# Relation layer of a two-layer graph kernel: block offsets, squares, denominator and bf16 casts move from VectorE to ScalarE

## The chip, the cores and the metric

The program runs on one core of one Trainium2 chip. The metric is the device time of one execution in microseconds (us), the median over several runs. In the profile PE is TensorE, DVE is VectorE, ACT is ScalarE, POOL is GpSimd and SP is SyncE; a "q" behind an engine's name (DVEq) is that engine's sequencer.

## The reference, cut to what matters

There are 6250 nodes of 16 features and 206250 edges, sorted by destination, each with a type out of 230. Layer 0 (the relation layer) sums, for each destination, messages that were scaled on a hyperbolic ball; layer 1 (the attention layer) is a softmax per destination and channel.

```python
# layer 0
msg_tan = einsum('ei,eio->eo', h_tan[src], rel_weight[etype]) + rel_emb[etype]
msg = exp_map_zero(msg_tan, c)          # tanh(s*n) * v / (s*n), n = norm of v, s = sqrt(c) = 0.1
lam = 2.0 / (1.0 - c * sum(msg * msg, axis=-1) + EPS)
wl = w * lam                            # w: one weight per destination
numer = segment_sum(wl[:, None] * msg, dst)
denom = segment_sum(wl, dst) + EPS
h_agg = project_to_ball(numer / denom[:, None], c)
# layer 1
e1, e2 = w_m * feat[src][:, :, None], w_a * feat[src][:, :, None]   # w_m, w_a = efeat @ W + b
attn = softmax of e2 over the edges of a destination
ft = segment_sum(e1 * attn, dst).sum(axis=1)
```

## The kernel before, in words

**Prologue.** TensorE multiplies every node's features with all 230 relation matrices; the results go to a table of 6250 x 230 rows of 16 floats in HBM. Nodes are sorted by in-degree and cut into groups of 128, one node a partition.

**Relation layer.** A group is worked off in one or more windows of up to `S` = 48 edges a partition. There are 50 windows, two to a turn of a hardware loop (`q` = 0 and 1, two gather buffers `gath[:, q]`). The steps of window k are these.

- `window_start(w, q)` works out where each partition's edges begin (`bst`, capped at the number of edges) and how many remain (`rem`), and raises `bst_ready`. It is called for window k+2 while window k is worked on.
- On GpSimd, `pair_block` waits for `bst_ready` and gathers the table indices of a window (`blkidx`, line 361); `table_rows` then issues one indirect DMA for each edge slot, 18 to 48 of them (`gather`, line 366), each of 128 table rows. After the first three gathers of window k GpSimd waits until all gathers of window k-1 have landed, then calls `pair_block` for window k+1, then issues the rest.
- When the gathers of window k have landed (semaphores `tg0`, `tg1`), `relation(i, q)` on VectorE squares the 128 x 768 tile, sums it to one norm a slot, has ScalarE take square root and tanh (`slot_norms`), works out the scale and the weight `lam`, multiplies the tile by it (line 1117, which raises `l0_math` and so frees the buffer for window k+2), and adds the sums to `numer` and `lamsum`.
- In each of the first 50 windows VectorE also does one chunk of the edge attributes for the next layer (`split_chunk`): it splits fp32 into three bf16 parts (a cast of 1584 columns, a subtraction, a cast of 1056, a subtraction; lines 1073 to 1080). SyncE brings the chunks in and out.

After the loop `nodes` finishes the layer for all groups but two (line 1172 raises `h2_early`), GpSimd scatters the new features to HBM (line 425), and the last two windows and groups follow.

**Attention layer.** 50 more windows; GpSimd gathers, TensorE, VectorE and ScalarE work together.

What sets the order is each engine's own program order and the semaphores named above.

Of the kernel before, what the change touches and what calls it, by code (L numbers as in the profile page):

```python
# [10 lines left out]
ALU = mybir.AluOpType  # L11
ACT = mybir.ActivationFunctionType
AX = mybir.AxisListType
ds = bass.ds
# [50 lines left out]
def build(nc, x, src, dst, efeat, etype, relw, loopw, relemb, wmsg, bmsg, wattn, battn, out, scratch):  # L65
# [3 lines left out]
    with ctx:  # L69
# [57 lines left out]
        numer = stage[0:GP, 0:(GC + 1) * D].rearrange("p (c d) -> p c d", d=D)  # L127
        tbl = (at(0, RO, GP), at(RO, RO, GP), stage[0:GP, (GC + 1) * D:(GC + 1) * D + RO])
# [5 lines left out]
        sl = work[0:GP, S * D:S * D + 6 * S].rearrange("p (j s) -> p j s", s=S)  # L134
        macc = work[0:GP, 0:BLK * IO].rearrange("p (s c) -> p s c", c=IO)

        def col256(j, n=1):
# [13 lines left out]
        lamsum = sb("lamsum", [GP, GC + 1])  # L151
# [27 lines left out]
        bstf = sb("bstf", [GP, 2])  # L179
        bst = sb("bst", [GP, 2], I32)  # L180
# [3 lines left out]
        valid = sb("valid", [GP, 2, S])  # L184
# [5 lines left out]
        lsum = sb("lsum", [GP, 1])  # L190
        nsum = sb("nsum", [GP, D])
# [18 lines left out]
                 "bst_ready blk_in tg0 tg1 l0_math n2_ready th_ready hnorm hnorm_out h2_early h2_ready h2_out "  # L210
# [448 lines left out]
        def _(act):  # L659
# [55 lines left out]
            def slot_norms(k):  # L715
# [9 lines left out]

            with act.Fori(0, rest) as i:
                for q in range(2):
                    slot_norms(2 * i + q)
            node_norms(0, GE, 0)
            for q in range(2):  # L730
                slot_norms(rest * 2 + q)
# [74 lines left out]
        def _(dve):  # L806
# [12 lines left out]
            V.memset(lamsum[:], 0.0)  # L819
# [170 lines left out]
            V.memset(numer, 0.0)  # L990
# [66 lines left out]
            def window_start(w, q, done):  # L1057
                g, _ = window(dve, w)
                n = tabs[0:GP, ds(w, 1)]
                V.scalar_tensor_tensor(bstf[:, q:q + 1], n, float(S), start[:, ds(g, 1)], ALU.mult, ALU.add)  # L1060
                V.scalar_tensor_tensor(rem[:, q:q + 1], n, -float(S), deg[:, ds(g, 1)], ALU.mult, ALU.add)
                V.drain()
                V.tensor_scalar(bst[:, q:q + 1], bstf[:, q:q + 1], float(E), None, ALU.min)
                V.drain().then_inc(done, 1)


            cum = [dve.alloc_register("cumV0"), dve.alloc_register("cumV1")]
            for r in cum:
                dve.reg_mov(r, 0)
# [12 lines left out]

            window_start(0, 0, m["bst_ready"])
            window_start(1, 1, m["bst_ready"])
# [3 lines left out]
            V.memset(ef6[:, :, :, KE - 1:KE], 0.0)  # L1088
            def relation(i, q):
                k = 2 * i + q  # L1090
                G = gath[:, q, :, :]
                g, ns = window_slots(dve, k)
                dve.reg_add(cum[q], cum[q], ns)
                V.tensor_scalar(valid[:, q, :], iotaf[:, 0:S], rem[:, q:q + 1], None, ALU.is_lt)
                V.drain()
                dve.wait_ge(m["blk_in"], 16 * k + 16)
                dve.sem_inc(m["passed"], 1)
                window_start(k + 2, q, m["bst_ready"])
                dve.wait_ge(tgath[q], dve.snap(cum[q]) * 16)
# [3 lines left out]
                dve.wait_ge(m["th_ready"], k + 1)  # L1103
                ts(sl[:, 2, :], sl[:, 2, :], SQC, None, ALU.mult)
                V.reciprocal(sl[:, 4, :], sl[:, 2, :])
                V.drain()
                tt(sl[:, 3, :], sl[:, 3, :], sl[:, 4, :], ALU.mult)
                tt(sl[:, 4, :], sl[:, 3, :], sl[:, 3, :], ALU.mult)
                tt(sl[:, 4, :], sl[:, 4, :], sl[:, 0, :], ALU.mult)
                ts(sl[:, 4, :], sl[:, 4, :], -CURV, 1.0, ALU.mult, ALU.add)  # L1110
                ts(sl[:, 4, :], sl[:, 4, :], EPS, 0.5, ALU.add, ALU.mult)
                V.reciprocal(sl[:, 5, :], sl[:, 4, :])
# [244 lines left out]
```

## Time and profile before

| | us |
|---|---|
| timed runs (3), median | 5789.7 |
| lowest, highest | 5782.48, 5790.03 |
| profiled execution, its own time (span) | 6186.3 |
| of it, first index gather to last table gather (relation loop) | 2387 |
| of it, attention layer | about 3324 |
| POOL busy, share of the span | 4127.4, 67% |
| DVE busy, share of the span | 3377.7, 55% |

The profiled execution is one execution that is recorded row by row. It took 396.6 us more than the median of the timed runs, so a stretch in it isn't one to one a stretch of the timed runs. Busy time doesn't count register, branch and wait instructions; the idle time in front of an instruction is put down to what ended it.

### The profile page before, as it was taken

The page shows a single profiled execution, that of the slowest core. Times are in us where ns is not written, and L with a number is a line of the kernel's source. Part 1 is how long each engine was busy: PE and PEld are TensorE (multiplying, and loading weights), DVE is VectorE, ACT ScalarE, POOL GpSimd, SP SyncE. Part 2 cuts the span into 40 slices and gives each one's busy share as a digit, 9 for nine tenths or more (in the row PEclk, how much of TensorE's full clock was granted, in tenths as well). Part 3 has the DMA queues.
Part 4 walks back from the last instruction along what each step waited for, and adds up shares of the span by engine and source line. Part 5 has one row for each costly group of instructions (what it writes and reads, how often), then busy time and mean ns, then how long its engine had stood idle before and what let it go on. Part 6 is the DMA issues. An engine that isn't in the chain of part 4 may idle for free.

```text
span 6186.3 us, 57752 instructions
## 1 busy us (share of the span) xinstructions
PE 2771.2 (45%) x13599; PEld 1922.8 (31%) x13600; DVE 3377.7 (55%) x4115; ACT 1391.2 (22%) x1710; POOL 4127.4 (67%) x3718
## 2 busy tenths in 40 slices
PE   4620000000000000002777877787877777777777
PEld 1100000000000000001555555555555555555555
DVE  5222222221222212133777787878888878878776
ACT  5620000000000000001333332333323322322222
POOL 4456667666767776656666677767777767777761
PEclk9999999999999999999888888888898889888888
DMA  6931111111111111111111111111111111110100
GB/s 205 354 120 34 34 34 29 32 31 23 35 23 25 34 21 24 23 30 27 24 29 29 28 21 29 21 29 21 29 21 21 21 29 21 21 21 21 21 15 16
DMA packets 172707, 250.79 MB, mean 41 GB/s; under 512 B 69718, under 2 KB 126565, under 8 KB 166150
## 3 DMA queue, kind: packets, MB, share of 16 engines
q0 software_dynamic: 126352, 99.98, 9.2%
q1 hardware_dynamic: 45764, 147.97, 6.7%
q10 hardware_dynamic: 562, 2.52, 0.2%
q8 instruction: 10, 0.16, 0.0%
q14 instruction: 19, 0.15, 0.0%
HBM read 112.63 MB, written 136.62 MB: 40 GB/s over the span
## 4 chain that ended last, share of the span: by engine, by line
issue 23%; DVEq 21%; PE 21%; DVE 16%; POOL 9%; another core or an unknown queue 3%; DMA 2%; SPq 2%; ACT 1%; POOLq 1%; ACTq 0%
POOL gath L366 9%; PE psS L595 8%; PE psS L600 7%; DVEq L1300 6%; PE psW L589 5%; DVE stage L1259 4%; DVEq L1266 3%; DVE stage L1303 3%; SPq L268 2%; DVE arena L1259 1%; DVE work L829 1%; DVEq L1259 1%; DVEq L830 1%; DMA table<-stage 1%
## 5 line engine op out<-in xcount | busy, mean ns | idle before, releaser
L366 POOL DMA_INDIRECT gath<-h_dram,hidx x1695 | 2070.2, 1221 | 899.1 <-issue 569.0
L366 POOL DMA_INDIRECT gath<-table,blkidx x1648 | 1615.8, 980 | 530.2 <-issue 522.6
L583 PE MATMUL psT<-identb,stage 128*100 128x128 bf16 x2448 | 228.6, 253 | 2573.7 <-DVEq L1215 2558.5
L600 PE MATMUL psS<-stage,ident 128*128 128x256 f32 x3390 | 943.0, 435 | 170.5 <-DVE stage L1303 168.3
L583 PEld LDWEIGHTS psT<-identb,stage 128*100 128x100 bf16 x2448 | 206.5, 152 | 2608.8 <-DVEq L1215 2511.8
L595 PE MATMUL psS<-arena,ident 128*128 128x256 f32 x3390 | 839.8, 385 | 0.5 <-issue 0.5
L600 PEld LDWEIGHTS psS<-stage,ident 128*128 128x128 f32 x3390 | 714.7, 218 | 327.1 <-DVE stage L1303 208.9
L1259 DVE TENSOR_TENSOR arena<-psW,gath 128x768 f32 (+1 forms) x565 | 523.2, 952 | 498.5 <-PE psW L589 267.3
L589 PE MATMUL psW<-wst,stage 100*128 100x256 bf16 x3390 | 577.2, 290 | 281.2 <-DVE arena L1259 135.8
L595 PEld LDWEIGHTS psS<-arena,ident 128*128 128x128 f32 x3390 | 610.5, 193 | 72.2 <-issue 0.7
L763 ACT ACTIVATE arena<-arena 128x1536 f32<-128x1536 f32 (+1 forms) x294 | 421.5, 1434 | 930.7 <-DVE arena L1290 928.6
L1259 DVE TENSOR_TENSOR stage<-psW,gath 128x768 f32 (+1 forms) x565 | 515.0, 950 | 53.2 <-remote 34.3
L1303 DVE TENSOR_TENSOR stage<-stage,arena (+1 forms) x294 | 499.2, 1698 | 31.5 <-ACT arena L763 3.8
L717 ACT ACTIVATE work<-work 128x48 f32<-128x48 f32 x50 | 12.1, 243 | 2202.1 <-DVE work L1102 1365.9
L1290 DVE TENSOR_TENSOR arena<-arena,psT 128x1536 f32 (+2 forms) x294 | 495.4, 1685 | 0.0
L589 PEld LDWEIGHTS psW<-wst,stage 100*128 100x128 bf16 x3390 | 286.1, 101 | 592.7 <-DVE arena L1259 210.5
L758 ACT ACT_TABLE_LOAD x50 | 64.2, 1283 | 1184.2 <-PE psS L603 1161.6
L1275 DVE TENSOR_TENSOR work<-work,arena 128x1536 f32<-128x1536 f32 x171 | 300.9, 1759 | 15.7
L753 ACT COPY stage<-psT 100x1024 bf16<-100x1024 bf16 x306 | 301.2, 997 | 12.9 <-PE psT L583 12.7
L1060 DVE SCALAR_TENSOR_TENSOR bstf<-tabs,info 128x1 f32 (+1 forms) x52 | 8.3, 160 | 406.6 <-issue 406.6
L361 POOL DMA_INDIRECT blkidx<-pairp,bst x50 | 49.8, 997 | 262.0 <-remote 143.2
L537 PE MATMUL psW<-stage,work 102*128 102x460 bf16 (+1 forms) x392 | 171.7, 580 | 89.7 <-ACT arena L685 44.4
(240 smaller groups left out, 2494.6 us busy)
## 6 DMA issues: line engine op xcount, KB each, us to landing
table<-arena SPq DMA_DIRECT2D x128, 460.0 KB
ef<-arena SPq DMA_DIRECT2D x50, 805.7 KB
table<-stage SPq DMA_DIRECT2D x64, 460.0 KB
gath<-h_dram,hidx POOLq DMA_INDIRECT x1695
gath<-table,blkidx POOLq DMA_INDIRECT x1648
arena<-in_edge_attr SPq DMA_DIRECT2D x50, 257.8 KB
table<-arena SPq DMA_DIRECT2D x4, 345.0 KB
info<-info_dram POOLq DMA_DIRECT2D x2, 432.0 KB, 10.6
```

The costliest lines, as they stand in the source:

```text
L366: pool.indirect_dma_start(out=gath[:, q, s, :], out_offset=None, in_=rows, in_offset=bass.IndirectOffsetOnAxis(ap=idx[:, q, s:s + 1].bitca ...
L583: last = nc.tensor.transpose(psTb[0:KE, t % 2, j, 0:GP], efs[:, 8 * t + j, :], identb[0:GP, 0:GP])
L589: last = nc.tensor.matmul(psW[0:GP, h % 2, j * IO:(j + 1) * IO], efT[:, q, h * HALF + j, 0:GP], wst[:, c0:c0 + IO], start=True, stop=True)
L595: nc.tensor.matmul(psS[0:GP, 0:IO], ident[0:GP, 0:GP], score[:, q, s, :], start=False, stop=False)
L600: nc.tensor.matmul(psS[0:GP, IO:2 * IO], ident[0:GP, 0:GP], prod[:, c0:c0 + IO], start=False, stop=False)
L753: nc.scalar.copy(efT[:, q, 8 * t:8 * t + 8, 0:GP], psTb[0:KE, t % 2, :, 0:GP]).then_inc(m["efT_sb"], 1)
L763: nc.scalar.activation(v, v, ACT.Exp).then_inc(m["exp_done"], 1)
L1259: V.tensor_tensor(dst_ap.rearrange("p s (i o) -> p s i o", o=D), psW[0:GP, s, 0:HALF * IO].rearrange("p (s i o) -> p s i o", i=D, o=D), bc ...
L1275: V.tensor_tensor(macc, macc, score[:, q, ds(b * BLK, BLK), :], ALU.max).then_inc(m["scored"], 1)
L1290: V.tensor_tensor(blk, blk, mnew.unsqueeze(1).to_broadcast([GP, n, IO]), ALU.subtract).then_inc(m["sub_done"], 1)
L1300: V.drain()
L1303: V.tensor_tensor(pr, pr, score[:, q, ds(b * BLK, n), :].rearrange("p s c -> p (s c)"), ALU.mult).then_inc(m["q_ready"], 1)
```

## The change

The diff touches the relation layer alone. Its short description names the attention layer too (TensorE's order, the release of gather buffers), but no line of the diff stands there, and TensorE, GpSimd and SyncE have the same instructions in the same order in both programs.

- `window_start` moves from VectorE to ScalarE, with the cap written as a Relu and a subtraction; `rem` is worked out by ScalarE one window at a time. It stands behind the same wait on `blk_in` as before.
- ScalarE waits for the gathers and does the squares (`sq_done`); VectorE keeps the sum and the maximum.
- ScalarE does, behind square root and tanh, the square of tanh and the affine step to the denominator, so that VectorE takes one reciprocal of 96 columns in place of two of 48 and several small operations.
- The weight is written beside the scaled messages (17 columns a slot), so that one reduction and one addition replace two of each; `lamsum` becomes a column of `sums`.
- The two casts of a chunk go to ScalarE (`chunk_parts`); the two subtractions stay on VectorE, each handed over by a semaphore (`ef_hi`, `ef_res`, `ef_mid`).

```diff
+            def window_start(w, q):
+                g, _ = window(act, w)
+                n = tabs[0:GP, ds(w, 1)]
+                nc.scalar.activation(bstf[:, q:q + 1], n, ACT.Identity, bias=start[:, ds(g, 1)], scale=float(S))
+                nc.scalar.drain()
+                nc.scalar.activation(bover[:, q:q + 1], bstf[:, q:q + 1], ACT.Relu, bias=minus_e[:], scale=1.0)
+                nc.scalar.drain()
+                nc.scalar.activation(bst[:, q:q + 1], bover[:, q:q + 1], ACT.Identity, bias=bstf[:, q:q + 1], scale=-1.0)
+                nc.scalar.drain().then_inc(m["bst_ready"], 1)
...
+            def slot_norms(i, q):
+                k = 2 * i + q
+                act.wait_ge(m["blk_in"], 16 * k + 16)
+                act.sem_inc(m["passed"], 1)
+                window_start(k + 2, q)
...
+                nc.scalar.activation(rem[:, q:q + 1], tabs[0:GP, ds(k, 1)], ACT.Identity, bias=deg[:, ds(g, 1)], scale=-float(S))
+                act.wait_ge(tgath[q], act.snap(cumt[q]) * 16)
+                act.sem_inc(m["passed"], 1)
+                nc.scalar.activation(sq, gath[:, q, :, :], ACT.Square).then_inc(m["sq_done"], 1)
                 act.wait_ge(m["n2_ready"], k + 1)
-                nc.scalar.activation(sl[:, 2, :], sl[:, 1, :], ACT.Sqrt)
+                nc.scalar.activation(s_z, s_n2, ACT.Sqrt, scale=CURV)
                 nc.scalar.drain()
-                nc.scalar.activation(sl[:, 3, :], sl[:, 2, :], ACT.Tanh, scale=SQC).then_inc(m["th_ready"], 1)
+                nc.scalar.activation(s_th, s_z, ACT.Tanh)
+                nc.scalar.drain()
+                nc.scalar.activation(s_fac, s_th, ACT.Square)
+                nc.scalar.drain()
+                nc.scalar.activation(s_half, s_fac, ACT.Identity, bias=halfone[:], scale=-0.5).then_inc(m["th_ready"], 1)
+
+            def chunk_parts(t, j):
+                act.wait_ge(m[f"efc_in{j}"], t * 16 + 16)
+                act.sem_inc(m["passed"], 1)
+                nc.scalar.copy(ef6[:, j, :, HI:MID].rearrange("p r (t d) -> p r t d", d=D),
+                               efc[:, j, :, :].unsqueeze(2).to_broadcast([PN, CHR, 3, D])).then_inc(m["ef_hi"], 1)
+                act.wait_ge(m["ef_res"], t * 2 + (j + 1))
+                act.sem_inc(m["passed"], 1)
+                nc.scalar.copy(ef6[:, j, :, MID:LO].rearrange("p r (t d) -> p r t d", d=D),
+                               efres.unsqueeze(2).to_broadcast([PN, CHR, 2, D])).then_inc(m["ef_mid"], 1)
...
             def split_chunk(t, j):
-                dve.wait_ge(m[f"efc_in{j}"], t * 16 + 16)
-                raw = efc[:, j, :, :]
-                V.tensor_copy(ef6[:, j, :, HI:MID].rearrange("p r (t d) -> p r t d", d=D),
-                              raw.unsqueeze(2).to_broadcast([PN, CHR, 3, D]))
-                V.drain()
-                tt(efres, raw, ef6[:, j, :, HI:HI + D], ALU.subtract)
-                V.tensor_copy(ef6[:, j, :, MID:LO].rearrange("p r (t d) -> p r t d", d=D),
-                              efres.unsqueeze(2).to_broadcast([PN, CHR, 2, D]))
-                V.drain()
+                dve.wait_ge(m["ef_hi"], t * 2 + (j + 1))
+                V.tensor_tensor(efres, efc[:, j, :, :], ef6[:, j, :, HI:HI + D], ALU.subtract)
+                V.drain().then_inc(m["ef_res"], 1)
+                dve.wait_ge(m["ef_mid"], t * 2 + (j + 1))
                 V.tensor_tensor(ef6[:, j, :, LO:LO + D], efres, ef6[:, j, :, MID:MID + D], ALU.subtract)
                 V.drain().then_inc(m["ef6_split"], 1)
...
             def relation(i, q):
                 k = 2 * i + q
-                G = gath[:, q, :, :]
-                g, ns = window_slots(dve, k)
-                dve.reg_add(cum[q], cum[q], ns)
-                V.tensor_scalar(valid[:, q, :], iotaf[:, 0:S], rem[:, q:q + 1], None, ALU.is_lt)
-                V.drain()
-                dve.wait_ge(m["blk_in"], 16 * k + 16)
-                dve.sem_inc(m["passed"], 1)
-                window_start(k + 2, q, m["bst_ready"])
-                dve.wait_ge(tgath[q], dve.snap(cum[q]) * 16)
-                tt(sq, G, G, ALU.mult)
-                row_sum(sl[:, 0, :], sq)
-                V.tensor_scalar(sl[:, 1, :], sl[:, 0, :], MIN_NORM, None, ALU.max).then_inc(m["n2_ready"], 1)
...
+                dve.wait_ge(m["sq_done"], k + 1)
+                row_sum(s_raw, sq)
+                V.tensor_scalar(s_n2, s_raw, MIN_NORM, None, ALU.max).then_inc(m["n2_ready"], 1)
                 dve.wait_ge(m["th_ready"], k + 1)
...
+                V.reciprocal(sl[:, 4:6, :], sl[:, 2:4, :])
+                V.drain()
+                V.scalar_tensor_tensor(scaled[:, :, D], iotaf[:, 0:S], rem[:, q:q + 1], s_lam, ALU.is_lt, ALU.mult)
+                V.tensor_tensor(s_fac, s_th, s_rz, ALU.mult)
+                V.drain()
+                tt(s_fac, s_fac, scaled[:, :, D], ALU.mult)
+                V.tensor_tensor(scaled[:, :, 0:D], gath[:, q, :, :], bc(s_fac, D), ALU.mult)
                 V.drain().then_inc(m["l0_math"], 1)
-                row_sum(nsum[:], sq.rearrange("p s d -> p d s"))
...
+                row_sum(nsum[:], scaled.rearrange("p s d -> p d s"))
+                tt(sums[:, ds(g, 1), :].rearrange("p a d -> p (a d)"),
+                   sums[:, ds(g, 1), :].rearrange("p a d -> p (a d)"), nsum[:], ALU.add)
```

The next rows are instructions in program order: line, operation, output, inputs and shape. The first place is VectorE at the start of a window's turn (`relation`, from its first instruction up to the squares); before the change this stands there (ISA rows are register work, `tabs`, `info` and `rem` hold the window plan).

```order
L1094 TENSOR_SCALAR valid<-iotaf,rem 128x48
L1096 ISA
L231 ISA
L231 TENSOR_LOAD stage
L231 ISA x2
L1060 ISA x2
L1060 SCALAR_TENSOR_TENSOR bstf<-tabs,info 128x1
L1061 ISA
L1061 SCALAR_TENSOR_TENSOR rem<-tabs,info 128x1
L1063 TENSOR_SCALAR bst<-bstf 128x1
L1099 ISA
L829 TENSOR_TENSOR work<-gath 128x768
```

On VectorE, the whole arithmetic of a window's turn is this after the change (from the sum of squares to the sum of the scaled messages).

```order
L1130 TENSOR_LOAD stage
L1130 ISA x2
L1131 REGISTER_ALU
L881 TENSOR_REDUCE work<-work 128x48
L1133 TENSOR_SCALAR work<-work 128x48
L1135 RECIPROCAL work<-work 128x96
L1137 SCALAR_TENSOR_TENSOR work<-iotaf,rem,work 128x48
L1138 TENSOR_TENSOR work<-work 128x48
L885 TENSOR_TENSOR work<-work 128x48
L1141 TENSOR_TENSOR work<-gath,work 128x48x16
L881 TENSOR_REDUCE nsum<-work 128x17
```

The block offsets (`bst`) and the squares have left VectorE. The second place is ScalarE in the same turn, from the offsets of the window after next to the end of the denominator, after the change; before, only two table loads, the square root and the tanh stood in the turn.

```order
L726 ACTIVATE bst<-bover,bstf 128x1
L237 ISA
L237 TENSOR_LOAD stage
L237 ISA x2
L739 ISA
L740 ISA
L740 REGISTER_ALU
L740 ACTIVATE rem<-tabs,info 128x1
L741 ISA
L743 ACTIVATE work<-gath 128x768
L744 REGISTER_ALU
L745 ACT_TABLE_LOAD
```

The squares stand behind the offsets, and there are still two table loads a turn. The third place is the chunk of edge attributes at the end of the turn: VectorE before, and then ScalarE after the change.

```order
L1071 ISA
L1073 CAST arena<-arena 125x33x48
L829 TENSOR_TENSOR arena<-arena 125x528
L1077 CAST arena<-arena 125x33x32
L1080 TENSOR_TENSOR arena<-arena 125x33x16
```

```order
L777 REGISTER_ALU
L776 UNCONDITIONAL_BRANCH
L754 ISA
L756 CAST arena<-arena 125x33x48
L760 CAST arena<-arena 125x33x32
L775 UNCONDITIONAL_BRANCH
```

The casts have moved; on VectorE the two subtractions remain.

## Rows read from the trace of the kernel before

**Rows 1.** Stretches: length; PE, PEld, DVE, ACT, POOL busy; PE clock; DMA share; GB/s.

```profile
355.00:2742.00 2387.00, 0.00 (x0) 0.00 (x0) 562.40 (x1262) 146.70 (x193) 1665.58 (x1698) 1.00 0.13 29
2742.00:2862.00 120.00, 5.29 (x44) 4.82 (x45) 49.58 (x131) 14.33 (x32) 54.74 (x56) 1.00 0.07 16
2862.00:6186.30 3324.30, 2566.19 (x13021) 1865.91 (x13019) 2630.27 (x2561) 1016.42 (x1271) 2269.10 (x1842) 0.88 0.11 23
```

**Rows 2.** Groups of POOL in the relation loop: count, busy, mean ns, idle, its releasers.

```profile
L366 POOL DMA_INDIRECT gath<-table,blkidx x1648 | 1615.8, 980 | 530.2 <-issue 522.6 <-DVEq L1118 4.1 <-DMA blkidx<-pairp,bst 3.2
```

**Rows 3.** Waits of POOL in the relation loop: total us, times, longest.

```profile
POOL gath L366 <- issue: 522.6, 1643, 5.8
POOL blkidx L361 <- remote: 143.2, 16, 14.2
POOL blkidx L361 <- DVEq L1064: 38.5, 4, 11.3
```

**Rows 4.** Timeline of POOL and DVE near 2610 us: start, duration, idle before it.

```profile
2604.47 0.94 POOL L366 DMA_INDIRECT gath<-table,blkidx  x1 [0.30 <-issue]
2608.81 0.16 DVE L1060 SCALAR_TENSOR_TENSOR bstf<-tabs,info 128x1 f32 x1 [10.87 <-issue]
2611.61 0.15 DVE L1063 TENSOR_SCALAR bst<-bstf 128x1 int32<-128x1 f32 x1 [1.24 <-issue]
2613.08 0.94 POOL L361 DMA_INDIRECT blkidx<-pairp,bst  x1 [7.67 <-remote]
```

**Rows 5.** Timeline of POOL and DVE in one window, 1604 to 1629 us.

```profile
1604.83 0.16 DVE L1060 SCALAR_TENSOR_TENSOR bstf<-tabs,info 128x1 f32 x1 [2.01 <-issue]
1605.19 0.15 DVE L1063 TENSOR_SCALAR bst<-bstf 128x1 int32<-128x1 f32 x1
...
1613.03 0.96 DVE L829 TENSOR_TENSOR work<-gath 128x768 f32<-128x768 f32 x1 [7.68 <-DMA gath<-table,blkidx]
1613.09 1.71 POOL L366 DMA_INDIRECT gath<-table,blkidx  x1 [0.30 <-issue]
...
1621.34 1.21 POOL L366 DMA_INDIRECT gath<-table,blkidx  x1 [0.30 <-issue]
1622.86 0.94 POOL L366 DMA_INDIRECT gath<-table,blkidx  x1 [0.30 <-issue]
...
1624.10 1.30 POOL L366 DMA_INDIRECT gath<-table,blkidx  x1 [0.30 <-issue]
1624.33 1.01 DVE L1073 CAST arena<-arena 125x1584 bf16<-125x1584 f32 x1 [0.51 <-issue]
...
1625.71 1.29 POOL L366 DMA_INDIRECT gath<-table,blkidx  x1 [0.30 <-issue]
...
1627.30 1.21 POOL L366 DMA_INDIRECT gath<-table,blkidx  x1 [0.30 <-issue]
```

**Rows 6.** Groups of DVE in the relation loop: count, busy us, mean ns, idle.

```profile
L1073 DVE CAST arena<-arena 125x1584 bf16<-125x1584 f32 x50 | 52.2, 1044 | 237.1 <-issue 237.1
L829 DVE TENSOR_TENSOR work<-gath 128x768 f32<-128x768 f32 x48 | 46.1, 961 | 195.6 <-DMA gath<-table,blkidx 116.3 <-issue 79.3
L1117 DVE TENSOR_TENSOR work<-gath,work 128x768 f32<-128x768 f32 x48 | 46.0, 958 | 34.4 <-issue 33.0
L1077 DVE CAST arena<-arena 125x1056 bf16<-125x1056 f32 x50 | 36.8, 737 | 35.2 <-issue 33.8
```

**Rows 7.** Groups of ACT from 355 us on, by shape: count, busy us, mean ns.

```profile
L763 ACT ACTIVATE arena<-arena 128x1536 f32<-128x1536 f32 x271 | 402.1, 1484 | 895.6 <-DVE arena L1290 893.6 <-issue 2.0
L719 ACT ACT_TABLE_LOAD x50 | 64.2, 1283 | 2.6
L740 ACT ACTIVATE ebstf<-tabs,info 128x1 f32 x50 | 14.7, 295 | 47.7 <-issue 47.7
```

**Rows 8.** Waits of POOL between the loop and the attention layer.

```profile
POOL h_dram L425 <- DVEq L1172: 33.7, 1, 33.7
POOL blkidx L407 <- ACTq L749: 12.7, 2, 12.4
```

More of the change, by code:

```diff
@@ L126, in build @@
         relW6 = stage[0:KT, 9240:9240 + (RO + D) // 2].bitcast(BF16)
-        numer = stage[0:GP, 0:(GC + 1) * D].rearrange("p (c d) -> p c d", d=D)
-        tbl = (at(0, RO, GP), at(RO, RO, GP), stage[0:GP, (GC + 1) * D:(GC + 1) * D + RO])
+        sums = stage[0:GP, 0:(GC + 1) * (D + 1)].rearrange("p (c d) -> p c d", d=D + 1)
+        numer, lamsum = sums[:, :, 0:D], sums[:, :, D]
+        tbl = (at(0, RO, GP), at(RO, RO, GP), stage[0:GP, (GC + 1) * (D + 1):(GC + 1) * (D + 1) + RO])
         work = sb("work", [128, BLK * IO + 10 * IO])
@@ L133, in build @@
         sq = work[0:GP, 0:S * D].rearrange("p (s d) -> p s d", d=D)
-        sl = work[0:GP, S * D:S * D + 6 * S].rearrange("p (j s) -> p j s", s=S)
+        sl = work[0:GP, S * D:S * D + 8 * S].rearrange("p (j s) -> p j s", s=S)
+        s_raw, s_n2, s_z, s_half, s_rz, s_lam, s_th, s_fac = (sl[:, j, :] for j in range(8))
+        scaled = work[0:GP, S * D + 8 * S:S * D + 8 * S + S * (D + 1)].rearrange("p (s d) -> p s d", d=D + 1)
         macc = work[0:GP, 0:BLK * IO].rearrange("p (s c) -> p s c", c=IO)
@@ L209, in build @@
                  "passed tab_ready wraw_in wsplit win_iota loop_n loop_t "
-                 "bst_ready blk_in tg0 tg1 l0_math n2_ready th_ready hnorm hnorm_out h2_early h2_ready h2_out "
+                 "bst_ready blk_in tg0 tg1 l0_math sq_done n2_ready th_ready ef_hi ef_res ef_mid hnorm hnorm_out h2_early h2_ready h2_out "
                  "scored start_ready src_in0 src_in1 ef_in idx_ready valid_in mold_ready m0_ready "
@@ L714, in _ @@
             pairs = rest + 1
-            def slot_norms(k):
+            start, deg = info[:, :, 2 * D], info[:, :, 2 * D + 1]
+            def window_start(w, q):
[7 more added lines that the diff above has]
+                nc.scalar.drain().then_inc(m["bst_ready"], 1)
@@ new lines, in _ @@
+            cumt = [act.alloc_register("cumA0"), act.alloc_register("cumA1")]
+            for r in cumt:
+                act.reg_mov(r, 0)
+            def slot_norms(i, q):
[3 more added lines that the diff above has]
+                window_start(k + 2, q)
+                g, ns = window_slots(act, k)
+                act.reg_add(cumt[q], cumt[q], ns)
+                nc.scalar.activation(rem[:, q:q + 1], tabs[0:GP, ds(k, 1)], ACT.Identity, bias=deg[:, ds(g, 1)], scale=-float(S))
+                act.wait_ge(tgath[q], act.snap(cumt[q]) * 16)
+                act.sem_inc(m["passed"], 1)
+                nc.scalar.activation(sq, gath[:, q, :, :], ACT.Square).then_inc(m["sq_done"], 1)
@@ L724, in node_norms @@
                     nc.scalar.activation(nrm[:, 1, a:b], nrm[:, 0, a:b], ACT.Sqrt).then_inc(m["hnorm_out"], 1)
+            for w in range(2):
+                window_start(w, w)
+            for j in range(TR):
+                act.wait_ge(m[f"tbl_out{j}"], 16 * (4 * TU + 8 * (j < 1)))
             with act.Fori(0, rest) as i:
                 for q in range(2):
-                    slot_norms(2 * i + q)
+                    slot_norms(i, q)
+                    with act.If(i < ECH // 2):
+                        with act.If(i > 0):
+                            act.wait_ge(m[f"ef6_out{q}"], i * 16)
+                            act.sem_inc(m["passed"], 1)
+                        chunk_parts(i, q)
+            with act.If(rest < ECH // 2):
+                for q in range(2):
+                    act.wait_ge(m[f"ef6_out{q}"], 16 * (ECH // 2 - 1))
+                    act.sem_inc(m["passed"], 1)
+                    chunk_parts(ECH // 2 - 1, q)
             node_norms(0, GE, 0)
             for q in range(2):
-                slot_norms(rest * 2 + q)
+                slot_norms(rest, q)
             node_norms(GE, GC, 3)
@@ L989, in _ @@
             V.memset(tabtmp, 0)
-            V.memset(numer, 0.0)
+            V.memset(sums, 0.0)
             dve.wait_ge(m["deg_T"], 1)
@@ L1109, in relation @@
[L1109 to L1112, printed above, removed]
-                V.drain()
-                tt(sl[:, 5, :], sl[:, 5, :], valid[:, q, :], ALU.mult)
-                row_sum(lsum[:], sl[:, 5, :])
-                tt(sl[:, 3, :], sl[:, 3, :], sl[:, 5, :], ALU.mult)
-                V.tensor_tensor(sq, G, bc(sl[:, 3, :], D), ALU.mult)
@@ L1118, in relation @@
[L1118 to L1123 removed]
+                g = dve.value_load(tabgn[:, ds(k, 1)], min_val=0, max_val=GC * GSTEP + GSTEP - 1) // GSTEP
```

30 lines of the change are left out of this document (5 added, 25 removed).

## The prediction

> **What bounds the kernel now.** I read the stretches first [rows 1]. The change lies in the relation loop, 2387 us of the 6186.3 us span. There GpSimd is busy for 1666 us, VectorE for 562 and ScalarE for 147. GpSimd's rows are 1648 table gathers with a mean of 980 ns [rows 2], and 50 index gathers. The usual gap behind a gather is 0.30 us, and a gather that nothing disturbs takes 0.94 [rows 5], so the loop can't be shorter than 1698 x 1.245 = 2114 us. The other 273 us are what the change can reach. They are of two kinds.
>
> First, long gathers: (980 - 940) ns x 1648 = 66 us [rows 2]. Second, waits [rows 3]. The index gather waits 143.2 us in 16 windows for something the view calls remote and 38.5 us in 4 for VectorE's sequencer at the drain of `window_start`. The gathers' "issue" time is 522.6 us, about 20 more than the usual gaps (1648 x 0.305). With a few small waits this second kind comes to 273 - 66 = some 205 us.
>
> What is the remote wait? In [rows 4] GpSimd ends its third gather at 2605.4 and resumes at 2613.08. VectorE writes `bst` at 2611.61, and its drain follows. So it is `bst_ready`: VectorE is late with the offsets. It is late because its rows stand far apart: from `bstf` to `bst` it takes 2.80 us in [rows 4], and 0.36 us for the same rows in [rows 5]. Long stretches of VectorE's turn run at such a slow pace, one instruction, register work included, every 0.70 us: it needs a whole window for its turn.
>
> **Are these 205 us in the timed runs?** This decides most of the size. The profiled execution is 396.6 us above the median of 5789.7, so the timed runs must save that much somewhere. If the slow pace were in them as well, all 396.6 us would have to come out of the attention layer (the prologue is only 355 us, and VectorE's pace there is the fast one): 3324 - 397 = 2927 us, with VectorE, which is busy for 2630 us there [rows 1], at 90%. If the pace belongs to the recorded execution, some 205 of the 396.6 are explained where they are seen, and the attention layer has to give only 190. I take the second as the likelier, and let the first be a rival.
>
> **The change part by part.**
>
> *Squares and casts.* Why are gathers long? [Rows 5] show it: 1.71 us under the squares, 1.21 just behind the start of the multiplication at line 1117, 1.30 under the first cast, 1.29 under the first subtraction and the second cast, 1.21 under the last subtraction; under the reduction that follows line 1117, 0.94. I laid every long gather of the loop against VectorE's rows of over 0.3 us above it, and shared its surplus over 0.945 us among them by overlap (reductions and reciprocals left out, since gathers under them alone aren't long). Squares: 14.3 us over 48 rows. First cast 14.5, second cast 7.0, over 50 each. Line 1117: 13.5 (0.28 a row). The subtractions: 4.7 and 9.0 (0.09 and 0.18 a row). Together 63 of the 66 us. The first three leave VectorE: 14.3 + 14.5 + 7.0 = 36 us. The rest, 27 us, stays, since the multiplication and both subtractions stay.
>
> Bounds: in the window of [rows 5] the surpluses are 0.77 + 0.27 + 0.36 + 0.35 + 0.27 = 2.0 us, of which 0.77 + 0.36 + 0.35 = 1.48 go; 50 such windows would give 74 us. Below, the two subtractions, now apart, may each meet a gather as often as the last one does now, (0.18 - 0.09) x 50 = 4.5 us back, and line 1117 too; I take 25 us as the low end. I take 36, since it is measured over the whole loop.
>
> No ScalarE row shows a long gather under it: gathers under table loads and activations alone stay at 0.94. But no ScalarE row of 768 columns or more runs in this loop, so that Square and copies do no harm is bounded from both sides: 0, or the same as VectorE's, 36 us, which would take back the whole. I take 0.
>
> The Trainium skill's page "SBUF — State Buffer" (section "Who interferes with whom") says that only VectorE and GpSimd share a port pair, that casts and operations with two SBUF inputs can hold it, that reductions never contend and that ScalarE waits for nobody; the trace agrees as to which rows lengthen a gather. It also says that the loser blocks for the whole instruction; the trace shows 0.28 to 0.30 us for a square or a first cast, not 1.
>
> *Offsets on ScalarE.* Three activations of some 0.295 us [rows 7] with drains, and register loads. They wait for the same `blk_in`, issued one window earlier. What hides them is the window itself: ScalarE's turn is three offsets and `rem` at 0.295 (1.2 us); squares and casts by columns, from 1484 ns for 1536 [rows 7], 0.74, 1.53 and 1.02 (a little more with the fixed part); two table loads of 1.283 [rows 7]; four small activations of 0.25; VectorE's reduction and maximum between (1.2), one subtraction (0.7); register work of 2 to 3. That is 13 to 15 us. The shortest window is 18 gathers and an index gather, 19 x 1.245 = 24 us. So GpSimd isn't kept waiting, and the price is 0. Queued behind ScalarE's wait for the gathers are the squares, the norms and the casts, for which VectorE waits, and behind its wait on VectorE's subtraction the next window's offsets; all are within the turn.
>
> *Denominator and sums.* About nine small VectorE rows a window go, and the reciprocal and the last reduction grow (96 columns for 48; 17 x 48 elements for 16 x 48). All this lies under GpSimd's gathers; 0. If the cover were gone, the chain from landing to sums would be 1 to 2 us shorter a window.
>
> *Chunk hand-overs.* SyncE sends a chunk out after the last subtraction, and nobody waits for it inside the loop before a whole turn later; 0.
>
> *After the loop* (120 us, [rows 1]) the scatters wait for `nodes`, and VectorE's chain is fed by the last windows. With VectorE at its fast pace the new features are ready before the last gather, so 0; at the slow pace up to 46 us (GpSimd's waits of 33.7 us before line 425 and 12.4 before line 407 [rows 8]).
>
> **Sum.** For the timed runs 5789.7 - 36 = 5754 us. For a profiled execution 6186.3 - 36 - 205 = 5945, and down to 5899 with the 46 us: VectorE keeps less than half of its rows a turn, so even at the slow pace it is done within a window.
>
> **The rivals.**
>
> *The slow pace is real (0.17).* Then the waits go in the timed runs too: 5789.7 - 36 - 205 = 5549, with the 46 us 5503; at half the price 5651. For it: the pace is in the trace, and it makes GpSimd wait. Against: the 396.6 us above.
>
> *A port that blocks whole instructions (0.03).* If each removed row kept GpSimd off for its full length, 52.2 + 36.8 + 46.1 = 135 us would go [rows 6]: 5655. Against: the gathers under them are longer by a third of that at most, by their means. This is what the rule of the Trainium skill's page "SBUF — State Buffer" on the blocked loser would make of it.
>
> *No change (0.15).* The rows that stay catch what the others leave. If line 1117 and both subtractions came to 0.45 us each, 8 + 13 + 18 = 39 us would come back, or ScalarE's rows hurt as VectorE's did: 5790.
>
> *Slower (0.11): ScalarE's turn outgrows a window.* The offsets now stand in ScalarE's queue behind the casts of the window before, which wait for VectorE's subtraction. If ScalarE fell into the slow pace, its 45 or so instructions would take 32 us and the waits 8 more. The loss is the sum of max(0, T - 1.245 (n + 1)) over 50 windows with n from 18 to 48, 33 on average: 13 us at T = 32, 40 at 36, 97 at 40. So from T = 36 us the change loses; at 40 the time is 5790 - 36 + 97 = 5851. Against: T is 13 to 15 by the rows, and ScalarE's rows in this loop show no such pace, though they are few.
>
> **How the numbers follow.** The forecast has the remaining 0.54, with its own range of 5716 to 5765 by the bounds above. A measurement of this kernel can tell about 0.2%, 12 us, from no change. Faster by more than that: 0.54 + 0.17 + 0.03 = 0.74; within it 0.15; slower 0.11. The range of 8 in 10 reaches down to 5600, which takes in the port rival and the half-priced pace and leaves out 0.09, and up to 5793, which leaves out the 0.11: together no more than 0.20.
>
> **What would show it.** In the profile after: the mean of the table gather falls from 980 to about 960 ns, with long gathers left under the multiplication and the subtractions alone; the index gather's waits of 143.2 and 38.5 us fall below 30; the relation loop goes from 2387 to some 2150 us; the attention layer stays within 1%. I am wrong if the mean stays at 980, if new waits before the index gather end at ScalarE's sequencer, or if the timed gain is several times what the gathers give back, which would mean that the waits were in the timed runs.

## The result, and the profile after

The changed kernel takes 5719.7 us (median of 4 runs, 5717.77 to 5723.61); the kernel before, timed with it, 5786.1 (4 runs, 5778.27 to 5790.03). The ratio is 0.9886, 95% interval 0.9874 to 0.9898: 66 us faster, where 36 were forecast. The time lies in the range given.

The profiled execution of the changed kernel has a span of 5717.1 us. Its stretches (that between the two is left out), cut where the last table gather of the relation loop ends and where the attention layer's gathers begin (columns as in [rows 1]):

```profile
356.20:2502.50 2146.30, 0.00 (x0) 0.00 (x0) 358.51 (x585) 407.26 (x648) 1626.73 (x1698) 1.00 0.15 32
...
2573.90:5717.10 3143.20, 2523.64 (x13048) 1859.80 (x13046) 2630.95 (x2561) 1019.98 (x1275) 2227.80 (x1845) 0.87 0.11 25
```

The loop takes 2146 us; "some 2150" was forecast. The table gather (answers [rows 2]; busy us, mean ns, idle before it):

```profile
L368 POOL DMA_INDIRECT gath<-table,blkidx x1648 | 1579.3, 958 | 504.6 <-issue 501.6
```

958 ns, where 960 was forecast. The index gather's waits up to the end of the loop (answers [rows 3]; total us, times, longest):

```profile
POOL blkidx L363 <- DMA table<-arena: 70.6, 1, 70.6
POOL blkidx L363 <- issue: 14.9, 49, 0.3
```

The index gather waits once, for the table before the loop begins, and else only the usual 0.3 us a time. ScalarE's new rows in the loop (the groups that took the place of [rows 6]):

```profile
L756 ACT CAST arena<-arena 125x1584 bf16<-125x1584 f32 x50 | 75.6, 1512 | 14.9 <-DMA arena<-in_edge_attr 9.2
...
L743 ACT ACTIVATE work<-gath 128x768 f32<-128x768 f32 x50 | 42.1, 842 | 1389.0 <-DMA gath<-table,blkidx 1389.0
```

One window of it, timeline of POOL, ACT and DVE (start, duration; answers [rows 5]):

```profile
1527.29 1.51 ACT L756 CAST arena<-arena 125x1584 bf16<-125x1584 f32 x1
1527.39 0.95 POOL L368 DMA_INDIRECT gath<-table,blkidx  x1 [0.31 <-issue]
...
1528.64 0.95 POOL L368 DMA_INDIRECT gath<-table,blkidx  x1 [0.30 <-issue]
1528.81 0.96 DVE L1141 TENSOR_TENSOR work<-gath,work 128x768 f32<-128x768 f32 x1
...
1532.24 0.71 DVE L1117 TENSOR_TENSOR arena<-arena 125x528 f32<-125x528 f32 x1 [0.41 <-issue]
1532.39 1.38 POOL L368 DMA_INDIRECT gath<-table,blkidx  x1 [0.30 <-issue]
...
1534.07 0.95 POOL L368 DMA_INDIRECT gath<-table,blkidx  x1 [0.30 <-issue]
1534.19 0.71 DVE L1120 TENSOR_TENSOR arena<-arena 125x528 bf16<-125x528 f32 x1 [1.25 <-ACT arena L760]
```

Two things are to be seen. ScalarE's rows don't lengthen the gathers that start under them: the first cast runs across two starts, and both gathers take 0.95. In the whole loop 35 of its 49 squares of this shape and all 100 casts run across a start; 185 gathers start under them, and none of these takes over 1.00 us. And of the three VectorE instructions that stay, the multiplication and the second subtraction, begun 0.17 and 0.12 us *after* a gather's start, do no harm, while the first subtraction, begun 0.15 us *before* one, lengthens it to 1.38.

So far the loop, the gather's mean and the waits stand where they were forecast; and yet the gain is nearly double. The figure of comparison must then be wrong: the loop of 2387 us [rows 1].

### The profile page after: what moved, and what is told of

It reads as the page before. It is cut to its first block, busy times and chain, and to the rows that moved or that the text cites. A ratio compares the mean times of both kernels' runs of the same rounds, so it can differ in the third digit from the quotient of the medians.

```text
span 5717.1 us, 57545 instructions
## 1 busy us (share of the span) xinstructions
PE 2725.2 (48%) x13599; PEld 1913.8 (33%) x13600; DVE 3138.9 (55%) x3359; ACT 1651.2 (29%) x2166; POOL 4044.6 (71%) x3718
## 4 chain that ended last, share of the span: by engine, by line
POOL 28%; PE 23%; issue 16%; DVEq 14%; DVE 12%; DMA 2%; SPq 2%; POOLq 1%; ACT 1%; ACTq 0%
POOL gath L368 27%; PE psS L597 11%; PE psS L602 7%; DVEq L1322 7%; DVE stage L1281 4%; PE psW L591 4%; DVE stage L1325 3%; DVEq L1288 2%; SPq L270 2%; DVEq L1281 1%; DVEq L1237 1%; DVEq L1250 1%; POOL h_dram L427 1%; DVE work L885 1%; DMA table<-stage 1%
## 5 line engine op out<-in xcount | busy, mean ns | idle before, releaser
L368 POOL DMA_INDIRECT gath<-h_dram,hidx x1695 | 2035.5, 1201 | 764.6 <-issue 562.6
L368 POOL DMA_INDIRECT gath<-table,blkidx x1648 | 1579.3, 958 | 504.6 <-issue 501.6
L602 PE MATMUL psS<-stage,ident 128*128 128x256 f32 x3390 | 924.7, 428 | 180.5 <-DVE stage L1325 180.1
L881 DVE TENSOR_REDUCE work<-work 128x48 f32<-128x768 f32 x50 | 47.6, 953 | 1529.7 <-ACT work L743 1529.7
L597 PE MATMUL psS<-arena,ident 128*128 128x256 f32 x3390 | 826.3, 380 | 0.5 <-issue 0.5
L602 PEld LDWEIGHTS psS<-stage,ident 128*128 128x128 f32 x3390 | 701.8, 215 | 332.4 <-DVE stage L1325 224.2
L1281 DVE TENSOR_TENSOR stage<-psW,gath 128x768 f32 (+1 forms) x565 | 513.7, 948 | 14.8 <-issue 14.8
L743 ACT ACTIVATE work<-gath 128x768 f32<-128x768 f32 x50 | 42.1, 842 | 1389.0 <-DMA gath<-table,blkidx 1389.0
L634 PE MATMUL psS<-efraw,ident 128*128 128x512 f32 x100 | 102.5, 1128 | 183.7 <-DVEq L1250 183.7
## 6 DMA issues: line engine op xcount, KB each, us to landing
info<-info_dram POOLq DMA_DIRECT2D x2, 432.0 KB, 10.8
```

Of the source, the lines that this page charges most:

```text
L368: pool.indirect_dma_start(out=gath[:, q, s, :], out_offset=None, in_=rows, in_offset=bass.IndirectOffsetOnAxis(ap=idx[:, q, s:s + 1].bitca ...
L597: nc.tensor.matmul(psS[0:GP, 0:IO], ident[0:GP, 0:GP], score[:, q, s, :], start=False, stop=False)
L602: nc.tensor.matmul(psS[0:GP, IO:2 * IO], ident[0:GP, 0:GP], prod[:, c0:c0 + IO], start=False, stop=False)
L1281: V.tensor_tensor(dst_ap.rearrange("p s (i o) -> p s i o", o=D), psW[0:GP, s, 0:HALF * IO].rearrange("p (s i o) -> p s i o", i=D, o=D), bc ...
```

## The experiments

Two questions. First, where do the 66 us come from: **theory P**, all from gather lengths, the waits at the 0.70-us pace ([rows 3], [rows 4]) being a matter of the one recorded execution; against **theory L**, partly from those waits, which would then be in the timed runs too. The four kernels of this part were run beside 15 runs of the kernel before (median 5776.5).

**1. The kernel before, recorded once more.** No edit.

> The kernel before once more, unchanged, to record it a second time. Theory P (all of the 66 us lie in the lengths of the table gathers, and the slow pace of VectorE belonged to the one recorded execution): the span comes near the timed 5786 us, the index gathers' waits sum to under 15 us, and the gathers' surplus over 0.945 us sums to about 100 us (2.0 us a window, as in the window at 1604 to 1629 us shown ahead of the prediction), not 66. Theory L (the slow pace is in the timed runs in part; ports give 36 us and the end of the waits for late block offsets gives 30): the waits for the offsets come again with at least 30 us, and the surplus stays near 66 us.

5775.4 us, span 5773.7. Its stretches, gather group, waits of the index gather, and one window:

```profile
355.00:2571.30 2216.30, 0.00 (x0) 0.00 (x0) 589.53 (x1327) 150.24 (x199) 1696.75 (x1698) 0.50 0.14 31
...
2642.50:5773.70 3131.20, 2513.50 (x13047) 1853.91 (x13046) 2628.38 (x2561) 1019.50 (x1275) 2309.32 (x1845) 0.87 0.12 25
```

```profile
L366 POOL DMA_INDIRECT gath<-table,blkidx x1648 | 1649.5, 1001 | 504.5 <-issue 501.3 <-DMA blkidx<-pairp,bst 3.1
```

```profile
POOL blkidx L361 <- DVEq L1064: 69.7, 1, 69.7
POOL blkidx L361 <- issue: 14.9, 49, 0.3
```

```profile
1516.09 0.96 DVE L829 TENSOR_TENSOR work<-gath 128x768 f32<-128x768 f32 x1 [26.37 <-DMA gath<-table,blkidx]
1516.20 1.67 POOL L366 DMA_INDIRECT gath<-table,blkidx  x1 [0.30 <-issue]
...
1523.84 0.96 DVE L1117 TENSOR_TENSOR work<-gath,work 128x768 f32<-128x768 f32 x1
1524.41 1.20 POOL L366 DMA_INDIRECT gath<-table,blkidx  x1 [0.30 <-issue]
...
1527.17 1.28 POOL L366 DMA_INDIRECT gath<-table,blkidx  x1 [0.30 <-issue]
1527.37 1.01 DVE L1073 CAST arena<-arena 125x1584 bf16<-125x1584 f32 x1 [0.51 <-issue]
1528.46 0.71 DVE L829 TENSOR_TENSOR arena<-arena 125x528 f32<-125x528 f32 x1
1528.76 1.30 POOL L366 DMA_INDIRECT gath<-table,blkidx  x1 [0.30 <-issue]
1529.24 0.73 DVE L1077 CAST arena<-arena 125x1056 bf16<-125x1056 f32 x1
1530.04 0.71 DVE L1080 TENSOR_TENSOR arena<-arena 125x528 bf16<-125x528 f32 x1
1530.36 1.21 POOL L366 DMA_INDIRECT gath<-table,blkidx  x1 [0.30 <-issue]
```

The waits for late offsets are gone with nothing changed (the 69.7 us are the one wait before the loop begins), and the loop is 171 us shorter than in [rows 1]. The execution of 6186.3 us was an odd one. But the gathers are *longer* in the ordinary one: 1001 ns against 980 [rows 2]. Added up over the loop's 1698 gathers, the time over 0.945 us is 94.7 us here and 63.7 in the execution that was priced; GpSimd's idle time is 519 us here and 721 there. Theory P holds, and L falls.

**2 to 4. One part of the change at a time**, from the kernel before. Squares alone:

```diff
+                act.wait_ge(tgath[q], act.snap(cumt[q]) * 16)
+                nc.scalar.activation(sqa, gath[:, q, :, :], ACT.Square).then_inc(m["sq_done"], 1)
...
-                tt(sq, G, G, ALU.mult)
+                dve.wait_ge(m["sq_done"], k + 1)
```

> The kernel before with the squares alone on ScalarE. Theory P: the squares cost 0.77 us of gather length in each of 50 windows, so up to 38 us go, less what the later operations of the window, which now meet the gathers at another phase, give or take (15 us either way): 5740 to 5765. Theory L: 14 us go, 5772.

Casts alone (`chunk_parts` on ScalarE, both subtractions left):

```diff
-                V.tensor_copy(ef6[:, j, :, HI:MID].rearrange("p r (t d) -> p r t d", d=D),
...
+                dve.wait_ge(m["ef_hi"], t * 2 + (j + 1))
...
+                        chunk_parts(i, q)
```

> The kernel before with the two bf16 casts alone on ScalarE. Theory P: 0.36 + 0.35 us a window go, 36 us, less what the two subtractions then meet (up to 20): 5750 to 5770. Theory L: 21 us go for the ports, and VectorE's turn is hardly shorter in instructions: 5765.

Offsets alone (`window_start` on ScalarE by three activations):

```diff
-                window_start(k + 2, q, m["bst_ready"])
...
+                act.wait_ge(m["blk_in"], 16 * k + 16)
+                window_start(k + 2, q)
```

> The kernel before with the block offsets alone on ScalarE (the rest of a window's arithmetic, and the number of edges left, stay on VectorE). Theory P: no long operation moves, so within 0.2% of before; a few us either way through the phase of the later operations. Theory L: the offsets are no longer behind VectorE's turn, so the 30 us of late offsets go: 5756.

| kernel | ratio to before (95%) | us against before | loop, us | gathers over 0.945 us, sum |
|---|---|---|---|---|
| before, recorded again | | | 2216 | 94.7 |
| squares alone | 0.9937 (0.9924 to 0.9951) | -38.6 | 2179 | 58.0 |
| casts alone | 0.9949 (0.9936 to 0.9963) | -30.3 | 2177 | 55.4 |
| offsets alone | 0.9996 (0.9987 to 1.0005) | -2.4 | 2217 | 95.6 |
| the change (against its own 5786.1) | 0.9886 (0.9874 to 0.9898) | -66.4 | 2146 | 23.2 |

GpSimd's idle time in the loop is 519 us in each of these; only gather lengths differ. Squares and casts make the gain, the offsets nothing. The casts shorten their loop by 39 us and the timed runs by 30: what follows the loop took 9 us longer in that recording (3212 us for 3203).

Both kernels came out a little under the times expected (5737.9 us for 5740 to 5765, 5746.3 for 5750 to 5770), since rows that stayed on VectorE gave back as well. Shared out by overlap as in the prediction, the multiplication falls from 11.4 to 2.9 us when the squares leave, and the two subtractions fall from 19.6 to 7.0 when the casts leave, while the other rows that stay rise by some 3 us in either kernel. So a row's price isn't fixed.

**The second question: why does one square cost 0.62 us a row here, and one multiplication 0.23, or 0.00 after?** In these traces it hangs on where the instruction begins against GpSimd's row of gathers, one each 1.25 us. Over the 49 or 50 windows of the recording of experiment 1: squares begin 1.10 us after a gather's start (median), run 0.82 us past the next start, and that gather is 0.62 us longer on average; the multiplication runs 0.39 past, 0.23 longer; the changed kernel's multiplication begins 0.18 us after a start, 0.00. **Theory T**: an instruction with two SBUF inputs costs what is left of it when a gather starts, less 0.1 to 0.2 us, and nothing where it begins after the start. **Theory E**: the price is the engine's; what runs on VectorE pays. A pause on VectorE, a reciprocal in a buffer of its own, tells them apart, as it moves nothing to another engine. These four were run beside 9 runs of the kernel before (median 5776.6).

**5. The kernel before with a pause ahead of the squares.**

```diff
+                V.reciprocal(pause[:, 0:24], pause[:, 48:72])
+                V.drain()
                 tt(sq, G, G, ALU.mult)
```

> The kernel before, with all its work on VectorE, and one addition: a reciprocal of 24 columns on VectorE between the landing of the window's rows and the squares, some 0.36 us. Theory T (timing: a two-input VectorE instruction lengthens only the gather whose row starts while it runs, by what is left of it; one begun after the gather's start costs nothing): the squares begin 1.03 to 1.23 us after a gather's start now and the next gather starts at 1.25; with the pause they begin 0.14 to 0.35 us inside the next. The squares' surplus falls from 30 us to 0 to 3, the multiplication's from 11 us to about 0 as the grid moves, casts and subtractions keep 45 to 52 of theirs; the kernel takes 35 to 48 us less than before, about 5735, without one instruction moved. Theory E (engine: what the squares cost is paid wherever they run on VectorE, and only moving them off pays): surplus of the squares still about 30 us, time equal to before within 6 us.

5741.3 us, ratio 0.9935 (0.9922 to 0.9949), 35 us faster. Its timeline at the landing of a window:

```profile
1543.04 0.30 DVE L1102 RECIPROCAL pause<-pause 128x24 f32<-128x24 f32 x1 [25.95 <-DMA gath<-table,blkidx]
1543.15 0.94 POOL L367 DMA_INDIRECT gath<-table,blkidx  x1 [0.30 <-issue]
1543.42 0.96 DVE L831 TENSOR_TENSOR work<-gath 128x768 f32<-128x768 f32 x1
1544.40 0.94 POOL L367 DMA_INDIRECT gath<-table,blkidx  x1 [0.30 <-issue]
```

The squares cost 0. They stay on VectorE, begin 0.38 us later, and give as much as moving them to ScalarE did (0.9937). The multiplication fell to 7.0 us (from 11.4), not to 0. Theory E falls.

**6. The changed kernel, with the multiplication pushed across a start** (the reciprocal ahead of it done twice).

```diff
                 V.reciprocal(sl[:, 4:6, :], sl[:, 2:4, :])
                 V.drain()
+                V.reciprocal(sl[:, 4:6, :], sl[:, 2:4, :])
+                V.drain()
```

> The changed kernel, with the reciprocal of 96 columns done twice, so that everything behind it on VectorE comes 0.84 us later. Theory T (timing): the multiplication begins 1.02 us after a gather's start and runs 0.73 us past the next one's: 0.59 us each, 25 to 30 us in all where it costs 0.1 now; the first subtraction slides to 0.1 to 0.2 us inside a gather and its 16 us go to 0 to 3; the second may cost up to 7. Net 8 to 20 us slower than the changed kernel, about 5728 to 5740. Theory S (the sort of instruction: the multiplication is harmless now because its output has a stride of 17): multiplication 0, time within 5 us of the changed kernel.

5720.7 us, ratio 0.9898 (0.9883 to 0.9913); 0.9898 - 0.9886 = 0.0012 of 5777, about 7 us, over the change, less than the 8 to 20 expected; the loop is 18 us longer (2164 for 2146). What follows the loop differs from one recording to the next, 3215 us in the changed kernel's and 3201 in this one, so that a loop and a timed median agree to some 10 us only. Its timeline:

```profile
1495.07 0.96 DVE L1143 TENSOR_TENSOR work<-gath,work 128x768 f32<-128x768 f32 x1
1495.33 1.52 POOL L368 DMA_INDIRECT gath<-table,blkidx  x1 [0.30 <-issue]
...
1498.40 0.95 POOL L368 DMA_INDIRECT gath<-table,blkidx  x1 [0.30 <-issue]
1498.50 0.71 DVE L1117 TENSOR_TENSOR arena<-arena 125x528 f32<-125x528 f32 x1 [0.41 <-issue]
```

The multiplication now costs 0.58 us a row (28.6 us over the loop), and the first subtraction, which has slid to 0.10 us behind a start, 0.2 us in all where it cost 16.1. The instructions are the same; only their places differ. The timed ratio alone, whose interval meets the change's, would not decide; the rows do.

**7 and 8. The changed kernel with a pause ahead of the first subtraction, and ahead of both.**

```diff
                 dve.wait_ge(m["ef_hi"], t * 2 + (j + 1))
+                V.reciprocal(pause[:, 0:24], pause[:, 48:72])
+                V.drain()
                 V.tensor_tensor(efres, efc[:, j, :, :], ef6[:, j, :, HI:HI + D], ALU.subtract)
...
                 dve.wait_ge(m["ef_mid"], t * 2 + (j + 1))
+                V.reciprocal(pause[:, 0:48], pause[:, 48:96])
+                V.drain()
```

> The changed kernel with a pause (reciprocal of 24 columns, 0.36 us) ahead of the first subtraction of each chunk. Theory T (timing): the first subtraction begins 0.2 to 0.3 us inside a gather and its 16 us go to 0 to 3; the second then ends 0.37 us past a gather's start and costs 0.2 to 0.25 us each, 8 to 12 us where it costs 1.5 now. Net 4 to 9 us faster than the changed kernel. Theory E (engine): subtractions cost 16 and 1.5 as now, time equal to the changed kernel within 5 us.

> The changed kernel with the pause of 0.36 us ahead of the first subtraction and one of 0.53 us (48 columns) ahead of the second. Theory T (timing): both begin 0.2 to 0.3 us inside a gather, both cost 0 to 3 us in all; 13 to 17 us faster than the changed kernel, about 5700 to 5707, ratio to before about 0.986. Theory E (engine): 17 us of surplus as now, time equal to the changed kernel within 5 us.

First alone: 5701.7 us, 0.9865 (0.9850 to 0.9880). The first subtraction falls from 16.1 to 0 us, the second, now 0.39 us past a start, rises from 1.5 to 14.9, more than the 8 to 12 expected, so the loop is only 2 us shorter than the changed kernel's (2144). By the ratios the timed runs are about 12 us shorter, where 4 to 9 were expected, but the two intervals overlap, so this run speaks by its rows. Both: 5688.5 us, 0.9842 (0.9828 to 0.9855), loop 2125 us, sum over 0.945 us 4.5. That is 21 us less than the change in the loop and about 25 by the ratios, where 13 to 17 were expected; the gathers gave 18.7. A window of the latter, and its gather group:

```profile
1522.64 0.95 POOL L369 DMA_INDIRECT gath<-table,blkidx  x1 [0.30 <-issue]
1522.87 0.71 DVE L1121 TENSOR_TENSOR arena<-arena 125x528 f32<-125x528 f32 x1
1523.89 0.94 POOL L369 DMA_INDIRECT gath<-table,blkidx  x1 [0.30 <-issue]
...
1525.13 0.94 POOL L369 DMA_INDIRECT gath<-table,blkidx  x1 [0.30 <-issue]
1525.35 0.71 DVE L1126 TENSOR_TENSOR arena<-arena 125x528 bf16<-125x528 f32 x1
```

```profile
L369 POOL DMA_INDIRECT gath<-table,blkidx x1648 | 1558.8, 946 | 504.4 <-issue 501.7
```

This is the fastest of all: 1.58% under the kernel before, where the change itself is 1.14%. The two were timed each against the kernel before, on different occasions.

**9 and 10. What a cast does.** In experiment 1's recording 47 of the 50 first casts begin 0.07 to 0.35 us after a gather's start, 47 of the 50 second ones 0.48 us, and that gather ends 0.07 to 0.09 us after the cast does. So a cast harms a gather that is already under way. From the kernel of experiment 5, a second pause moves the first cast (beside 9 runs of before, median 5780.8):

```diff
+                V.reciprocal(pause[:, 0:24], pause[:, 48:72])
+                V.drain()
                 V.tensor_copy(ef6[:, j, :, HI:MID].rearrange("p r (t d) -> p r t d", d=D),
```

(experiment 10: two reciprocals of 48 columns in its place).

> The kernel before with the pause of 0.36 us ahead of the squares and another of 0.36 us ahead of the first cast; all work stays on VectorE. With the first pause alone the cast begins 0.31 us after a gather's start, is over before the next starts, and costs 0.36 us a row. With the second it begins 0.67 us inside and runs 0.43 us past the next start. Theory C (a cast holds back a gather only in that gather's first part, and costs the next one what is left of it, as a two-input instruction does): 0.2 to 0.35 us a row, so 0 to 8 us faster than with the first pause alone, with the shifted rows behind it adding up to 6 either way. Theory D (a cast costs the gather whose row it overlaps wherever it stands): 0.36 or more a row, no faster.

> The kernel before with the pause of 0.36 us ahead of the squares and 1.06 us (two reciprocals of 48 columns) ahead of the first cast, which then begins 0.1 us inside the next gather and is over before the one after. Theory C (a cast begun in a gather's first part holds it back to the cast's end): the same 0.35 us a row or some 0.1 us less, as the cast ends 0.2 us earlier against the gather; time within 8 us of the kernel with the first pause alone. Theory D' (a cast is like a two-input instruction, harmless once the gather has started): the cast costs 0, 15 to 20 us faster than with the first pause alone.

With the short pause 5726.2 us, 0.9906 (0.9891 to 0.9921); with the long one 5736.9, 0.9924 (0.9911 to 0.9938). The chunk under the short pause:

```profile
1499.60 0.95 POOL L367 DMA_INDIRECT gath<-table,blkidx  x1 [0.30 <-issue]
...
1500.18 1.19 DVE L1077 CAST arena<-arena 125x1584 bf16<-125x1584 f32 x1
1500.85 1.28 POOL L367 DMA_INDIRECT gath<-table,blkidx  x1 [0.30 <-issue]
1501.45 0.71 DVE L831 TENSOR_TENSOR arena<-arena 125x528 f32<-125x528 f32 x1
1502.23 0.73 DVE L1081 CAST arena<-arena 125x1056 bf16<-125x1056 f32 x1
1502.44 1.30 POOL L367 DMA_INDIRECT gath<-table,blkidx  x1 [0.31 <-issue]
1503.03 0.71 DVE L1084 TENSOR_TENSOR arena<-arena 125x528 bf16<-125x528 f32 x1
```

and the cast under the long pause:

```profile
1504.40 1.11 POOL L367 DMA_INDIRECT gath<-table,blkidx  x1 [0.30 <-issue]
1504.41 1.03 DVE L1079 CAST arena<-arena 125x1584 bf16<-125x1584 f32 x1
```

A cast begun 0.58 us into a gather leaves that gather alone (0.95) but crosses the next start and costs it 0.34 us; it also takes 1.19 us itself, for 1.01. When a cast begins at 0.01 us, the gather ends with the cast again (1.11 for 0.95). That is theory C; D and D' fall. With the long pause the time is some 6 us under experiment 5's by the ratios, within the 8 expected, though the cast's gather grows by 0.16 us in most rows, where 0.25 to 0.35 was expected. With the short pause the price was rightly put (0.34), but the gain over experiment 5 was 17 us for the 0 to 8 expected: I had not seen that both subtractions would slide to 0.6 us behind a start, so that a chunk has two long gathers (1.28, 1.30) where in experiment 5 it has three (1.29, 1.30, 1.20).

## Why the prediction was right or wrong

**The step that failed is the size of the gather lengthening**, the 36 us for the squares (14.3) and casts (14.5 and 7.0). The recording of experiment 1 has 30.3, 18.8 and 10.8 by the same sharing: 60 us. The rows that stay were forecast at an unchanged 27 us; they stand at 31.0 there (11.4, 6.5, 13.1) and at 17.7 after (0.1, 16.1, 1.5), so 13 us more went. 60 + 13 = 73; the rest of the loop, the rows that finish the last groups among it, rises by 2, and the sum over 0.945 us falls from 94.7 to 23.2, 71.5 us, beside 70 us in the loop and 66 in the timed runs.

Why was it too small? I took it from the whole loop of a recorded execution that I had myself called unlike the timed ones. In it VectorE's long stretches at 0.70 us an instruction put the same rows in other places against the gathers. In 33 of its 48 windows VectorE needs over 15 us from the squares to the last subtraction, and there squares and casts cost 0.65 us a window; in the 15 others it needs 14.6 to 14.8, as in experiment 1, and they cost 0.96; in experiment 1 it is 1.2. So the slow stretches account for a part; why the 15 windows still cost less than the ordinary ones stays open. The window of [rows 5] is one of the 15, and the upper bound from it, 74 us for squares and casts, was nearer than the mean of the odd loop.

**The slow pace in the recorded execution only: right.** Experiment 1 has none of its waits, and the attention layer, said to have to give 190 us, is 3131 us there for 3324, 193 less. The rival that took the waits into the timed runs falls, and so does "the gain is several times what the gathers give back".

**The numbers for the profile after (960 ns, 2150 us): they met (958, 2146), but by luck, through two errors that cancel.** The loop was to fall by 205 us of waits and 36 of gathers; against the ordinary recording it fell by 70 of gathers alone. The attention layer "within 1%" missed against [rows 1], by 5.4% (3143 for 3324), and met against experiment 1 (+0.4%).

**ScalarE's rows do no harm: right** (at most 1.00 us for the 185 gathers that start under its squares and casts). **Offsets at 0: right** (0.9996). The denominator and the hand-overs, also put at 0, weren't tried apart. **After the loop, 0: right**; the stretch between the loop and the attention layer is 71 us in experiment 1's recording and in the changed kernel's. **Line 1117 stays at 0.28 a row: wrong**; its place changed, and it costs nothing. With the squares alone moved (experiment 2) it already begins 0.17 us after a gather's start.

**The rival of the port.** The Trainium skill's page "SBUF — State Buffer" (section "Who interferes with whom") says that who issues first keeps the shared ports to the end of its instruction, and that order decides who waits. I had weighed it as a price of a whole instruction and set it against the row's mean; read with its order, it gives the remainder at the gather's start, and experiments 5 to 8 agree to within 0.1 to 0.2 us (0.71 us past a start cost 0.58, 0.27 cost 0.14). The other order isn't borne out for the multiplication, which takes 0.96 us though it begins 0.17 us into a gather, and casts don't follow the order: one begun 0.48 us into a gather still holds that gather back. So the runs show the order and the remainder; that a port is behind them is argued, not shown.

**No change:** the first subtraction did catch more (16.1 us for 6.5), but the multiplication and the last subtraction gave up more than that. **Slower:** ScalarE's turn never held GpSimd up; GpSimd's idle time is 519 us in the ordinary recording before and in the one after.

## What to carry to other kernels

Before pricing a row by its mean, look at whether the recorded execution is like those that were timed. If it isn't, the stretch that runs at the ordinary pace is a better guide, though here its 15 windows would have given 48 us for squares and casts, still short of 60; a second recording is better. Where one engine's instruction delays another's by overlap, ask for the phase: tabulate where each begins against the other's next start. A chain that is set off by the other engine's landings has a nearly fixed phase, and a pause of 0.38 us may do what moving the work does (35 us and 39 us here).

## What the runs showed of the hardware

- A VectorE instruction with two SBUF inputs, running when an indirect gather's row starts on GpSimd, lengthens that row by its remainder less 0.1 to 0.2 us (1.67 us for 0.94 under squares); begun 0.09 to 0.33 us after the start it costs 0.00 to 0.03 us a row (medians of the place, means of the cost, in experiments 5, 6 and 8 and the changed kernel).
- A cast on VectorE begun up to 0.5 us into a gather holds its end to 0.07 to 0.09 us after the cast's; begun at 0.58 us it leaves that gather at 0.95 us, and the cast takes 1.19 us for 1.01. Why casts differ stays open.
- ScalarE's squares (128 x 768) and casts (125 x 1584 and 125 x 1056) across a start leave the gather at 0.95 us, for 185 gathers in the changed kernel.
- VectorE's reductions and reciprocals across a start cost 0.00 us, in 49 windows each.
- The same program was recorded at 6186.3 and at 5773.7 us; the first had VectorE at 0.70 us an instruction for long stretches. What made it so stays open.
